# Window order and first gathers of a graph attention layer: two smallest windows first

**Profile.** One profiled execution on the slowest core, in us unless ns is written; L12 is line 12 of the kernel. 1 busy time (PEld: TensorE's weight loads), 2 busy tenths in 40 slices (PEclk: granted clock), 3 DMA queues, 4 the chain that ended last, 5 costly groups with the idle time before them and its releaser, 6 DMA issues. The chain is left out here.

```text
span 1674.3 us, 21377 instructions
## 1 busy us (share of the span) xinstructions
PE 1362.2 (81%) x7371; PEld 1125.7 (67%) x7371; DVE 1365.2 (82%) x1799; ACT 590.5 (35%) x1353; POOL 1126.1 (67%) x1204
## 2 busy tenths in 40 slices
PE   4785961666888888888889888999998899999985
PEld 2443731555777777777768777777777788778874
DVE  4788530879999999999889989889899988888841
ACT  7732220201332333333333333333343434344433
POOL 3854447447777777777777777777777777777501
PEclk9898985578999999999999999999999999999998
DMA  6673368447777777777777777776677777766400
GB/s 187 228 247 120 144 232 268 144 123 236 222 219 225 220 215 223 214 214 221 209 224 220 211 217 222 208 223 208 211 215 220 208 208 211 211 207 202 143 7 14
DMA packets 110971, 330.78 MB, mean 198 GB/s; under 512 B 21934, under 2 KB 31151, under 8 KB 110735
## 3 DMA queue, kind: packets, MB, share of 16 engines
q0 software_dynamic: 83744, 286.48, 57.5%
q1 hardware_dynamic: 27118, 42.92, 7.2%
HBM read 290.79 MB, written 38.54 MB: 197 GB/s over the span
## 5 line engine op out<-in xcount | busy, mean ns | idle before, releaser
L863 POOL DMA_INDIRECT ring<-kv_table,edge x863 | 820.6, 951 | 301.3 <-issue 259.9
L935 PE MATMUL m_agg<-ring,ident 128*128 128x256 f32 x1726 | 424.2, 396 | 41.2 <-DVE ring L1229 40.7
L935 PEld LDWEIGHTS m_agg<-ring,ident 128*128 128x128 f32 x1726 | 328.0, 197 | 88.8 <-DVE ring L1229 47.2
L1167 DVE TENSOR_TENSOR ring<-ring,m_ep 128x1536 f32<-128x1536 f32 (+3 forms) x165 | 254.0, 1540 | 98.2 <-DMA ring<-kv_table,edge 50.4
L1179 DVE TENSOR_TENSOR ring<-ring,m_x 128x1536 f32<-128x1536 f32 (+3 forms) x165 | 255.5, 1549 | 17.3 <-ACT m_x L1074 7.2
L1187 DVE TENSOR_REDUCE score<-ring 128x48 f32<-128x1536 f32 (+3 forms) x165 | 255.4, 1548 | 8.9
L925 PE MATMUL m_ep<-we,efT 99*128 99x96 f32 (+3 forms) x1184 | 171.6, 287 | 90.9 <-ACT efT L1057 67.4
L1229 DVE TENSOR_TENSOR ring<-ring,m_x 128x1536 f32<-128x1536 f32 (+3 forms) x158 | 241.1, 1536 | 3.6 <-ACT m_x L1074 3.6
L925 PEld LDWEIGHTS m_ep<-we,efT 99*128 99x128 f32 (+2 forms) x1184 | 156.8, 202 | 108.5 <-ACT efT L1057 82.0
L988 PE MATMUL m_v<-w,hT 128*128 128x256 f32 x784 | 189.8, 397 | 41.6 <-DVE o_out L1304 41.6
L988 PEld LDWEIGHTS m_v<-w,hT 128*128 128x128 f32 x784 | 150.9, 197 | 70.7 <-DVE o_out L1304 50.4
(11 more groups left out here) (163 smaller groups left out, 1579.7 us busy)
## 6 DMA issues: line engine op xcount, KB each, us to landing
node_table<-nt SPq DMA_DIRECT2D x49, 384.0 KB, 2.9
ring<-kv_table,edge POOLq DMA_INDIRECT x863, 3.7
kv_table<-kv SPq DMA_DIRECT2D x49, 256.0 KB, 2.5
x<-in_x SPq DMA_DIRECT2D x7, 896.0 KB, 8.1
w<-in_W SPq DMA_DIRECT2D x2, 1024.0 KB
blk<-in_dst,blk_no POOLq DMA_INDIRECT x50, 3.8
edge<-in_edges,ptr_i POOLq DMA_INDIRECT x49, 4.9
nd<-node_table,nid POOLq DMA_INDIRECT x49, 5.0
```

Of the source, the lines that this page charges most:

```text
L863: pool.indirect_dma_start(ring[:, PLACE[g] + i, :], None, t["kv"][:, :], bass.IndirectOffsetOnAxis(ap=edge[v % EDB][:, s0 + i, ED + 1:ROW] ...
L935: m = pe.matmul(p_agg[:, 0:D], ident[:], ring[:, PLACE[g] + i, D:2 * D], start=s0 + i == 0, stop=s0 + i == CAP[v] - 1)
L1167: nc.vector.tensor_tensor(a, a, p_ep[g % 2][:, 0:k * DH].rearrange("p (k d) -> p k d", d=DH).unsqueeze(2).broadcast_to([P, k, H, DH]), ALU.add
```

**Timings so far.**

- Time, median of 3 (lowest, highest): 1677.04 us (1673.64, 1677.06)
- Profiled execution: time, span: 1676.07 us, 1674.3 us
- PE (TensorE) busy: 1362.2 us, 81%
- DVE (VectorE) busy: 1365.2 us, 82%
- POOL (GpSimd) busy: 1126.1 us, 67%
- ACT (ScalarE) busy: 590.5 us, 35%
- Slot gathers, L863: 863, 951 ns of one; idle before them 301.3 us, of it 259.9 issue

**Computes.**

```python
xn = _layernorm(x, ln1_g, ln1_b)            # x is itself a layer norm of the input
q, k, v = xn @ Wq + bq, xn @ Wk + bk, xn @ Wv + bv          # (n, H, DH)
ep = ef @ We + be                                           # (E, DH)
scores = einsum('ehd,ehd->eh', q[dst], k[src] + ep[:, None, :]) * scale * ew[:, None]
attn = softmax of scores over the edges of each dst
out = segment_sum(attn[:, :, None] * v[src], dst) @ Wo + bo
x = x + alpha * out
x = x + beta * (gelu(layernorm(x) @ W1 + b1) @ W2 + b2)
x = x_in + x ;  x = x + layernorm(x) @ Wf.T + bf
```

**Patch.** The windows are taken in a new order: the two smallest (9 and 11 slots) first, then the others in descending order. Window numbers now mean the turn, so the sort compares with `turn_no`, a table made by GpSimd; it and `cap` are filled by 98 memsets of one column each (4 turns, 8 memsets, at each of the first node tiles) in place of one memset for each kind of cap, 18 of them, ahead of the tiles. In the window stage the edge and node gathers of window 1 are issued right behind those of window 0, and ScalarE's masks of window 1 come behind the first copies of edge features. The first chunk of the next window no longer comes last in VectorE's turn 0. The buffer `ex0` serves the window of 38, now turn 2.

```diff
-CAP = (38, 26, 25, 24, ... 12, 12, 11, 11, 9)
+RANKED = (38, 26, 25, 24, ... 12, 12, 11, 11, 9)
+ORDER = [NW - 1, NW - 2, *range(NW - 2)]
+CAP = tuple(RANKED[r] for r in ORDER)
...
-            for c in kinds:
-                lo, n = CAP.index(c), CAP.count(c)
-                nc.gpsimd.memset(cap[:, lo:lo + n], float(c)).then_inc(cap_made, 1)
...
+            def fixed(v):
+                nc.gpsimd.memset(turn_no[:, v:v + 1], float(ORDER[v])).then_inc(cap_made, 1)
+                nc.gpsimd.memset(cap[:, v:v + 1], float(CAP[v])).then_inc(cap_made, 1)
             power(0)
             pool.wait_ge(wprep, WPREP)
             for w in range(NW):
+                for v in range(min(4 * w, NW), min(4 * w + 4, NW)):
+                    fixed(v)
...
                 dve.wait_ge(sort_done, 14)
-                nc.vector.tensor_tensor(in_win, iota[:, 0:NW].unsqueeze(1).broadcast_to([P, NW, NW]),
+                dve.wait_ge(cap_made, 2 * NW)
+                nc.vector.tensor_tensor(in_win, turn_no[:].unsqueeze(1).broadcast_to([P, NW, NW]),
...
             edges(0)
             nodes(0)
+            edges(1)
+            nodes(1)
...
-            known, powered = 1, 0
+            known, powered = 2, 0
...
-                e = ex0[:] if w == 0 else p_x[:, 0:CAP[w] * H].rearrange("p (s h) -> p s h", h=H)
+                e = ex0[:, 0:CAP[w]] if w in wide else p_x[:, 0:CAP[w] * H].rearrange("p (s h) -> p s h", h=H)
...
             masks(0)
-            masks(1)
             for g in ahead(-1):
                 efT_copy(g)
+            masks(1)
...
-                if w and len(todo) > 0:
+                if len(todo) > 0:
                     chunk(todo[0])
...
-                if w == 0 and len(todo) > 0:
-                    chunk(todo[0])
                 for g in todo[1:]:
                     chunk(g)
```

More of the change, by code:

```diff
@@ L35 @@
 SCALE = DH ** -0.5
-CAP = (38, 26, 25, 24, 23, 22, 22, 21, 21, 21, 20, 20, 20, 19, 19, 19, 19, 19, 18, 18, 18, 18, 18, 17, 17,
+RANKED = (38, 26, 25, 24, 23, 22, 22, 21, 21, 21, 20, 20, 20, 19, 19, 19, 19, 19, 18, 18, 18, 18, 18, 17, 17,
        17, 17, 17, 16, 16, 16, 16, 16, 15, 15, 15, 15, 14, 14, 14, 14, 13, 13, 13, 12, 12, 11, 11, 9)
+ORDER = [NW - 1, NW - 2, *range(NW - 2)]
+CAP = tuple(RANKED[r] for r in ORDER)
 MAXC = max(CAP)
@@ L41 @@
 ROUNDS = E // GS + 1 + NW
-assert len(CAP) == NW and NG * GW == NW and HEADS * BLK >= E and NB * BATCH == COLS
+assert sorted(ORDER) == list(range(NW)) and NG * GW == NW and HEADS * BLK >= E and NB * BATCH == COLS
 KMAX = 6
@@ L77 @@
 LANDED = [16 * sum(CHUNKS[i][2] for i in range(g % INFLIGHT, g + 1, INFLIGHT)) for g in range(G)]
-assert all(BEFORE[g] >= g - INFLIGHT for g in range(INFLIGHT, G))
+assert all(max(BEFORE[:g + 1]) >= g - INFLIGHT for g in range(INFLIGHT, G))
+assert all(BEFORE[g] < FIRST[CHUNKS[g][0] - (CHUNKS[g][1] == 0)] for g in range(1, G))
 def turns(k):
@@ L169, in node_stage @@
         cap, many, over = sb("cap", [P, NW]), sb("many", [P, NW]), sb("over", [P, NW])
-        kinds = sorted(set(CAP))
+        turn_no = sb("turn_no", [P, NW])
         tr = [ps(f"n_tr{i}", [P, D]) for i in range(2)]
@@ L600, in rounds @@
                 dve.wait_ge(most_ps, 2)
-                dve.wait_ge(cap_made, len(kinds))
                 nc.vector.tensor_tensor(over[:], psum_a[:, 0:NW], cap[:], ALU.is_gt).then_inc(over_done, 1)
@@ L716, in window_stage @@
         score = [sb(f"score{i}", [P, MAXC, H]) for i in range(2)]
-        ex0 = sb("ex0", [P, CAP[0], H])
+        wide = [v for v in range(NW) if CAP[v] * H > D]
+        ex0 = sb("ex0", [P, MAXC, H])
         warm = sb("warm", [P, 1])
@@ L1195, in exps @@
             def exps(w):
-                return ex0[:] if w == 0 else p_x[:, 0:CAP[w] * H].rearrange("p (s h) -> p s h", h=H)
+                return ex0[:, 0:CAP[w]] if w in wide else p_x[:, 0:CAP[w] * H].rearrange("p (s h) -> p s h", h=H)
             def scaled(w):
```

**Estimate beforehand.** The prediction took GpSimd, issuing slot gathers, to bound the kernel from about 249 us. It summed 34.3 - 3 - 1 - 1 = 29 us saved and predicted 1648 us, with 8 in 10 between 1638 and 1660.

**Effect.** New time over old: 0.9817, so faster.

The changed kernel takes 1646.11 us (median of 4, 1645.1 to 1646.77) against 1677.05 us for the kernel before in the same job (1673.64 to 1678.76): ratio 0.9817, 95% interval 0.98 to 0.9834. Forecast were 1648 us, with 1638 to 1660.

What follows compares the result with a forecast made beforehand.

Steps and rivals of the forecast that it cites:

- GpSimd's gathers bound the kernel: From about 249 us GpSimd issues one slot gather every 1.25 us: 0.94 us of work and 0.3 us of issue.
- VectorE's first chunk would start 29 us earlier: Window stage start: chunk 0 (6 slots) landed about 10 us after 248.90 us, so VectorE starts some 29 us before 288.93.
- the 34.3 us of ring wait: At the start GpSimd stands 34.3 us: ring of 54, no slot free before all 38 are scored, weighed and summed.
- 3 us of the wait would remain: Reuse of the 38-slot window's places at about 348 us, its first sum ready at about 350: 3 of 34.3 us left.
- the two gathers up front cost 1 us: Start of window stage: two more gathers up front fall mostly into the 4.70 us wait for edges; cost 1 us.
- 80 more memsets cost 1 us: Node stage: some 80 memsets at 0.12 us are 9 us of GpSimd, but it has waits there; counted 1 us.
- the end would come out even: Drain at TensorE's speed: last windows one or two slots larger, but two whole windows moved to where TensorE was idle; even.

**Why the forecast was close, and which of its steps failed.**

The main cause of the measured 30.9 us is that GpSimd, which paces the window stage, stands 10.4 instead of 34.3 us before a full ring: 23.9 us. Two windows of 9 and 11 slots are summed early and give their places back, so GpSimd gets through 70 slots instead of 50 before it has to stop, and VectorE starts 27 us earlier, so the 38 slots are ready sooner after it stops. The time from its first to its last slot gather fell from 1334.0 to 1304.5 us. These 29.5 us are nearly all of the 30.5 us between the two profiled spans (1674.3 and 1643.8 us). This start can be reached in two ways that overlap: the new order alone, with nothing else changed in the window stage, took 1647.74 us; the old order with all the rest of the change took 1652.90 us (kernel before beside them 1679.22 us).

**That GpSimd's gathers bound the kernel: right.** Each gather costs it 0.95 us and 0.3 us of issue, in every kernel nearly alike, and what was taken from its wait came out of the total, within a few us. With the first chunk of the next window moved, with the early gathers and late masks, with both, and with the whole change the wait was 8.3, 19.3, 22.2 and 23.9 us shorter than before, and the gather phase 7.4, 20.5, 23.8 and 29.5 us. The Trainium skill, page "DMA: Bandwidth & Descriptors", section "SWDGE vs HWDGE vs iDMA", says that for a DMA issued from GpSimd, direct or indirect, software on that engine computes the descriptors. The profile agrees as far as it can, since it shows no descriptors: the 863 gathers keep GpSimd itself busy for 822 us in all.

**That VectorE's first chunk would start 29 us earlier: right.** It went from 288.93 to 261.54 us, 27.4 us. Its gathers had landed 11.8 us after the first of them, where the forecast took 10. With the early gathers and the late masks alone, in the old order, it started at 265.75 us and the kernel took 1658.98 us, 20.2 us less.

**What the forecast made of the 34.3 us of ring wait: incomplete.** It named the 38 slots ahead of all else and the masks (edge weights and padding terms of a window, made by ScalarE) that stood before the copies. It had places come free only when all 38 slots are summed; in fact the first chunk's sum frees the first: GpSimd went on at 350.3 us, when TensorE had been at its sums for 4 us. It left out a third part, an edit that it didn't mention at all: VectorE did the next window's first chunk at the end of turn 0. TensorE's product of edge features waited 9.36 us for that chunk, and the first sum, behind it in TensorE's order, ran at 346.15 us, although the weighing had begun at 331.05 and takes 1.5 us a chunk. Moving that chunk alone took 8.0 us off (1671.22 us). And the forecast let the order appear necessary. It isn't for most of the gain: with 38 slots first and the other edits made, the wait was 12.1 us, against 10.4 with the new order. Some 5 us of those 12.1 were again masks behind a late edge gather, a stop that no run took away in the old order. What the order adds to the other edits is 5.7 us of gather phase (1310.2 to 1304.5). Of that 1.7 us are ring wait, and 4.0 us GpSimd's waits for variances near the end, which the last point takes up.

**That 3 us of the wait would remain: failed, it was 10.4 us.** Both its ends were off. GpSimd reached the full ring at 345.5 us, not 348; the ring's last four places stay unused, because a chunk of 5 slots doesn't fit there. The first sum of the 38-slot window let it go on at 355.9 us, not 350. Three stops were found on the way to that sum: the fold of the layer norm's bias, which waited for the last weight load, and ScalarE's masks of the next two windows, each behind an edge gather issued late. They stood in for one another. Counted from the first slot gather the wait ended at 106.1 us in the changed kernel, at 106.2 without the first stop, at 106.8 without the first two, and only with all three gone at 102.0 us. So the first two gave nothing back, and all three some 4 us; what the third costs by itself wasn't run. The wait that was left then was 6.5 us. There GpSimd took 15.7 us from the last of the 38 slots to the full ring, 12 more slots, while landing, scoring, softmax, one further chunk, weighing and sum took 22.2 us. That these 6.5 us come from having 38 slots in the third turn is argued from this; no run put them elsewhere in the new order.

**That the two gathers up front cost 1 us: too much.** From the first edge gather to the first slot gather it took 7.2 us before, 7.1 us in both kernels that had the two extra gathers in the old order, and 5.3 us after the change, where the wait for the first edges fell from 4.70 to 0.27 us. And the two, 2.5 us of issue, no longer stand in the gather phase.

**That 80 more memsets cost 1 us: not settled.** They ran between 24 and 94 us. The first edge gather starts at 244.4 us after the change and 241.7 before. But the other kernels without the memsets had it at 242.2, 242.7 and 245.1 us, the others with them at 244.3 (twice), 244.9 and 247.0. The means are 2 us apart, and kernels of one kind differ by up to 3.4 us, so the executions differ by as much as the effect.

**That the end would come out even: it gave a little.** Ahead of its last slot gather GpSimd waited 7.1 us for the variances of the last layer norms, which VectorE makes, before and 2.9 us after, with the 9-slot window no longer last (6.9 us in the old order with all the other edits, 2.9 with the new order alone); the drain behind the last gather went from 91.4 to 89.5 us. The waits on the variances, from the waits between 1300 and 1583 us before, and between 1270 and 1555 us after:

```profile
POOL o_rstd L870 <- DVE o_veps L1290: 7.1, 3, 4.6
```

```profile
POOL o_rstd L877 <- DVE o_veps L1299: 2.9, 1, 2.9
```

These 6.1 us, and the 2.5 us of the two gathers, made good the 7.4 us by which the remaining wait was taken too small. The terms as measured add up to the 30.5 us between the spans within a us: 23.9 of wait, 4.2 of variances, 1.9 of drain and 2.5 of the two gathers, less 0.9 for the later first slot gather and 1.7 for four slow gathers behind the wait. That the total of 29 us came so near the measured 30.9 is partly luck: the errors of these terms cancelled.

**What to carry to other kernels.**

When one engine paces a stage, follow its one long wait back through every in-order queue, not only to the engine that the wait names: here it named TensorE's sum, but the sum stood behind a product that waited for VectorE or for a ScalarE copy behind masks behind a gather. The Trainium skill, page "Perfetto Trace Analysis", section "Optimization Strategy", says to find the gaps of the engine to be sped up and make what blocks them start sooner; this case agrees, and here removing one stop merely uncovered the next (12.24 us of VectorE's wait taken away, nothing gained). Where stops stand side by side, judge by when the wait ends and not by its length: with two of three stops gone GpSimd's wait was 9.0 instead of 10.8 us, and ended no sooner. A start-up stage with several edits should be taken apart before its gain is credited to the one in the title, since two of them may each bring most of it.

**What the runs showed of the hardware that was not expected.**

- A load of 0.5 KB, `alpha` broadcast to 128 partitions, held SyncE's issue for 3.40 us before and 8.35 us after the change, with the loads of Wo, W2 and Wf queued behind it. Over all nine kernels it took from 2.88 to 8.55 us. The two without window 1's gathers up front had 3.40 and 2.88, those with them from 4.46 to 8.55. From 240 to 280 us the DMA engines were busy for 0.83 and 0.81 of the time in the two, and for 0.86 to 0.88 in the others, whatever the load took there. So the gathers may have part in it, but no run separates them from the rest, and the cause stays open.

```profile
246.01 3.40 SPq L826 DMA_DIRECT2D oab<-in_alpha  x1
```

```profile
248.81 8.35 SPq L833 DMA_DIRECT2D oab<-in_alpha  x1
```

- Some of GpSimd's gathers take longer than the others' 0.95 us. Between 240 and 1640 us, every one of 1.3 us or more, in all nine traces, ran while VectorE weighed the 38 slots. Behind the long wait these were 1.62, 1.37 and 1.36 us after the change, and one of 5.55 us in the kernel with the edges of windows 3 and 4 early; ahead of it, 2.29 and 1.70 us in the kernel with those of window 3 alone early. It is the only window whose exponentials are read from a buffer in SBUF, `ex0`; for the others they lie in PSUM. But two gathers beside the same weighing took 0.95 and 1.09 us where only the first chunk of the next window was moved. No run moved the exponentials, so the cause stays open.
